# Dummy matmuls between the groups of scores of the first two batches

**Profile.** How to read it: one execution, slowest core, us unless ns; L and a number is a source line. 1 busy time by engine, 2 the same in 40 slices (tenths; PEclk the granted TensorE clock), 3 DMA queues, 4 the chain that set the end, 5 groups by cost and what they waited for, 6 DMA issues and landing times.

```text
span 1387.2 us, 28846 instructions
## 1 busy us (share of the span) xinstructions
PE 1325.5 (96%) x10312; PEld 853.1 (61%) x10312; DVE 951.4 (69%) x1874; ACT 613.8 (44%) x1133; POOL 274.6 (20%) x325
## 2 busy tenths in 40 slices
PE   4779999999999999989999999999999999999997
PEld 3347766666666667665555656665555656665655
DVE  4367777777777777666666666766666676666677
ACT  3466666666666666543333323332333333333321
POOL 4124333444444443240000000000000000000332
PEclk9589999999999999999999999999999999999999
DMA  6422222222222233001000100100010002000222
GB/s 187 103 66 66 66 66 67 65 65 65 65 65 65 65 97 72 13 9 47 0 0 1 45 0 0 45 0 0 0 45 0 0 1 90 0 0 1 76 91 92
DMA packets 81136, 62.33 MB, mean 45 GB/s; under 512 B 6944, under 2 KB 75200, under 8 KB 81088
## 3 DMA queue, kind: packets, MB, share of 16 engines
q1 hardware_dynamic: 81088, 61.69, 16.7%
HBM read 44.72 MB, written 16.81 MB: 44 GB/s over the span
## 4 chain that ended last, share of the span: by engine, by line
PE 83%; DVE 7%; ACT 4%; issue 3%; DMA 1%; POOL 1%; SPq 1%; DVEq 0%; ACTq 0%; POOLq 0%
PE bank L1067 74%; PE bank L1168 3%; PE bank L1132 3%; ACT prob L557 2%; DVE bn L781 1%; PE bank L1203 1%; PE bank L1178 1%; DVE sg_e L856 1%; ACT th_e L537 1%; PE bank L1151 1%; DVE hf_e L861 1%; DVE acc L872 1%; ACT au L566 1%; DVE parts L788 1%; DVE parts L785 1%
## 5 line engine op out<-in xcount | busy, mean ns | idle before, releaser
L1067 PE MATMUL bank<-h2h,gu_h 128*128 (+2 forms) x1280 | 431.2, 337 | 9.1 <-DVE hf_e L861 7.0
L1067 PE MATMUL bank<-h2h,gu_l 128*128 (+2 forms) x1280 | 430.6, 336 | 0.0
L1067 PE MATMUL bank<-h2l,gu_h 128*128 (+2 forms) x1280 | 430.6, 336 | 0.0
L1067 PE MATMUL bank<-dn_h,qst 128*128 128x256 f16 x768 | 209.3, 273 | 0.9 <-issue 0.9
L1007 DVE SCALAR_TENSOR_TENSOR prob<-prob,bank 128x512 f32<-128x512 f32 x192 | 131.4, 684 | 113.6 <-ACT prob L693 113.6
L1067 PE MATMUL bank<-dn_l,qst 128*128 128x256 f16 x768 | 209.3, 273 | 0.0
L1067 PE MATMUL bank<-dn_h,kst 128*128 128x256 f16 x768 | 209.3, 273 | 0.0
L693 ACT ACTIVATE prob<-bank 128x512 f32<-128x512 f32 x192 | 113.4, 591 | 195.9 <-PE bank L1067 195.5
L1067 PEld LDWEIGHTS bank<-h2h,gu_h 128*128 128x128 f16 x1280 | 125.0, 98 | 107.2 <-issue 18.8
L1067 PEld LDWEIGHTS bank<-h2h,gu_l 128*128 128x128 f16 x1280 | 125.2, 98 | 96.4
L1067 PEld LDWEIGHTS bank<-h2l,gu_h 128*128 128x128 f16 x1280 | 125.2, 98 | 80.1
(11 more groups left out here) (140 smaller groups left out, 2025.5 us busy)
## 6 DMA issues: line engine op xcount, KB each, us to landing
qst<-q_scratch SPq DMA_DIRECT2D x96, 64.0 KB, 3.0
kst<-k_scratch SPq DMA_DIRECT2D x96, 64.0 KB, 3.1
xa<-in_x SPq DMA_DIRECT2D x16, 256.0 KB, 3.8
staged<-in_gate_t SPq DMA_DIRECT2D x8, 512.0 KB, 4.0
staged<-in_up_t SPq DMA_DIRECT2D x8, 512.0 KB, 4.9
staged<-in_down_t SPq DMA_DIRECT2D x8, 512.0 KB, 5.8
xr<-in_x SPq DMA_DIRECT2D x16, 256.0 KB, 2.7
residual<-xr SPq DMA_DIRECT2D x16, 256.0 KB, 3.2
```

The source lines that it names most:

```text
L1067: mm = pe.matmul(dst, w, a, start=(i == 0), stop=(i == len(terms) - 1))
```

**Old kernel.**

| | before |
|---|---|
| time, median of 3 | 1385.17 us (1384.95 to 1389.62) |
| span of the profiled execution | 1387.2 us |
| instructions | 28846 |
| TensorE busy | 1325.5 us, 96% |
| VectorE busy | 951.4 us, 69% |
| ScalarE busy | 613.8 us, 44% |
| GpSimd busy | 274.6 us, 20% |

**Reference program.**

```python
h = _layernorm(x) * (1 + ca) + sa                 # modulation of c, per batch
qkv = jnp.einsum('bsd,ed->bse', h, w_qkv) + b_qkv  # 16 heads of 16
scores = jnp.einsum('bhqd,bhkd->bhqk', q, k) / math.sqrt(HEAD_DIM)
probs = jax.nn.softmax(scores, axis=-1)
out = jnp.einsum('bhqk,bhkd->bhqd', probs, v)
x = x + ga * (out @ w_o.T + b_o)
h = _layernorm(x) * (1 + cb) + sb
w = _top_p_weights(softmax(h @ router_w.T), 0.9)
for e in range(8):
    y = (silu(h @ gate_w[e].T) * (h @ up_w[e].T)) @ down_w[e].T
    out = out + y * w[:, e:e + 1]
x = x + gb * out
```

**Patch.** A function `filler(count)` emits `count` matmuls of 128x128 weights by 128x512 float16 columns, both from the weights `wq_h`, into bank 5; nothing reads the result. It does so in the iterations of batches 0 and 1 alone. Calls of it stand between the groups of scores, 32 matmuls in the first half of an iteration and 18 in the second, 100 in all. In the iteration of batch 0 TensorE first waits until the gates, which used bank 5, are ready.

```diff
--- before.py
+++ after.py
@@ -1290,26 +1290,42 @@
                         mm.then_inc(s["rt_done"], 1)
 
 
+                def filler(count):
+
+                    if isinstance(c.n, int) and c.n in (0, 1):
+                        for _ in range(count):
+                            pe.matmul(bank[:, 5, :], wq_h[:, 0, 0:P], wq_h[:, 0, P:P + 512], start=True, stop=True)
+
+                if isinstance(c.n, int) and c.n == 0:
+                    wait(pe, s["gates_ready"], 2)
                 gate_up_piece(0)
                 ln1_transposed()
+                filler(3)
                 scores(c, 2)
                 attention_by_token(0)
+                filler(4)
                 scores(c, 3)
                 attention_by_token(1)
                 gate_up_piece(1)
+                filler(4)
                 scores(c, 4)
                 q_or_k(0)
                 gate_up_piece(2)
+                filler(3)
                 scores(c, 5)
                 q_or_k(1)
                 attention_transposed()
                 gate_up_piece(3)
+                filler(3)
                 scores(c, 6)
                 v()
+                filler(3)
                 scores(c, 7)
                 gate_up_piece(4)
                 output_projection()
+                filler(4)
                 maxima_transposed()
+                filler(8)
                 gate_up_piece(5)
                 if not c.real and a.real:
                     gate_up_piece(6)
```

**Estimate beforehand.** TensorE at the lowered clock was taken to set the pace in batches 0 and 1; terms of -0.3, -2.5, +1.5 and -2.5 us made about -4 us, so 1381 us, 8 in 10 between 1376.5 and 1387.5.

**Outcome.** The kernel needs nearly the same time, 0.2% more.

| | before | after |
|---|---|---|
| time, median of 20 runs each | 1386.42 us (1384.44 to 1389.62) | 1389.45 us (1387.66 to 1391.18) |
| span of the profiled execution | 1387.2 us | 1387.9 us |
| TensorE busy | 1325.5 us | 1336.9 us |
| matmuls | 10312 | 10412 |

The ratio after to before is 1.002, 95% interval 1.0012 to 1.0027: about 2.8 us slower (the medians differ by 3.0). The forecast was 4 us faster.

A forecast was written before the change was run, and what follows sets the result against it.

The forecast's parts named there:

- the time saved at the raised clock pays for the dummies: Batches 0 and 1: 100 dummies, 22 us at full clock, much of it in waits; together about 4 us saved.
- only the stretch up to about 99 us can move the end: Scores and softmax of batches 0 and 1, about 34 to 99 us; what follows runs at full clock without dummies.
- the wait on the gates is free: Before the first dummies of batch 0: waiting costs nothing, since the gates are made by 28.4 us.
- the dummies hold the clock up: Batches 0 and 1, where the clock was 0.50 at 60-70 and 85-95 us: condition for the -4 us sum.
- its way to the slower side: Gap before transposed scores, over 1 us, drops the clock; three 1.3 us groups per batch exposed; about 1393 us.
- the likeliest case: Batches 0 and 1: the dummies keep the clock up, together about -4 us, giving 1381 us.
- Batch 0's scores: Batch 0's scores half: about -0.3 us, first dummies at the low clock, projections at the high one later.
- Batch 0's softmax half: -2.5 us: four weighted values save 3.4, about 1 us of dummies is exposed, the exponentials then bind.
- Batch 1's scores: +1.5 us: early savings of 2.3 pay for 11 dummies, then 0.65 and 0.87 come before the transposed maxima.
- Batch 1's softmax half: Batch 1, second half of the iteration: -2.5 us, the same as batch 0's softmax half.

**Why the prediction was wrong.**

The forecast was 4 us faster, added up from four stretches of batches 0 and 1: a batch's scores half runs from its first scores to its first transposed scores, its softmax half from there to behind its last weighted values. The forecast supposed that the time saved at the raised clock pays for the dummies. That step failed: the kernel became 2.8 us slower, 0.20% (0.12 to 0.27%).

**The main cause.** The dummies cost more where they stand ahead of the work that the chain waits for than the raised clock gives back. Against the second profile of the kernel before (time 1386.19 us, near its median), the changed kernel's profile (1389.57 us) took 1.56 us more in batch 0's scores half, 1.09 less in its softmax half, 2.32 more in batch 1's scores half and 0.53 more in its softmax half: +3.32 us, where the two times differ by 3.38 and the medians by 3.0. With the dummies among the scores alone the kernel was 0.31% slower than before (0.18 to 0.43%); with those of the softmax half and the transfer alone the ratio was 1.0 (0.9989 to 1.0011). With all 100 dummies cut from 512 to 64 columns the loss was gone (0.9999, 0.999 to 1.0009), so it is held time of TensorE and neither the instructions nor the wait on the gates.

**That only the stretch up to about 99 us can move the end: right.** From the second scores group of batch 2 to the end, all profiles took 1288.3 to 1289.1 us.

**That the wait on the gates is free: right.** The first scores of batch 0 started at 32.58 us after and at 33.10 before.

**That the dummies hold the clock up: half right.** From 50 to 85 us it was 1.00 in the changed kernel. In batch 1's softmax half it fell to 0.61 and 0.54 between 86 and 90 us, behind a wait for the maxima's transfer that eight dummies had cut to 1.26 us only. With 13 dummies the wait was 0.18 us and the clock stayed at 1.00. The forecast named this gap as its way to the slower side, but left it out of the likeliest case.

**Batch 0's scores, forecast at -0.3 us: a mis-sized term, +1.0 against the first profile of before and +1.6 against the second.** Eleven dummies stand ahead of the q projection. The first seven ran at the low level, 1.28 and 1.82 us in the chain, the other four at the high one, 0.97; part of them filled waits, and the q projection started 7.45 us behind the first scores instead of 5.13, 2.3 us later. The q and k projections at the high level gave back 2.5 (1.42 us each instead of 2.72 and 2.58), and two more groups of 0.65 us took 1.3 again, part of it in waits: +1.0 us at the seventh group of scores (11.9 us behind the first instead of 10.9), and it stayed so to the end of the half.

**Batch 0's softmax half, forecast at -2.5 us: -2.0 against the first profile, -1.1 against the second.** At the high level without any dummy in it, the half took 11.64 us (run with 13 dummies behind the maxima alone), with them 13.01. So the clock was worth 3.3 us against the first profile's 14.97, low throughout, and 2.5 against the second's 14.10, high for a part of it; the inner dummies took 1.4 of it back.

**Batch 1's scores, forecast at +1.5 us: right in size against the profile that the forecast read (19.26 against 17.75), but that was the dearer course of the kernel before.** It had the clock low until about 71 us, and the forecast let the first eleven dummies be paid by raising it. Profiled again, the kernel before had the high clock by 66.4 us without them and took 16.94 us for this half. With no dummy among the scores and the clock high throughout it took 16.34 us, with 24 of them 19.26: 2.92 us is the full price. The chain shows 1.5 of it as two groups (0.65 us ahead of scores, 0.86 ahead of the transposed maxima); the other 1.4 us are the eleven dummies ahead of q, which waited for GpSimd only 0.79 us without them.

**Batch 1's softmax half, forecast at -2.5 us: the largest mis-sized term, +0.5.** The clock fell in it, three of its dummies ran at the low level (1.36 us), and the five groups behind its first weighted values held the chain for 4.2 us. With the clock kept up by 13 dummies behind the maxima the half took 13.55 us, 1.3 us less, but not the 11.8 that the forecast assumed, and five groups of dummies still held the chain for 3.65 us. No run shows that 11.8 could be had without them: the forecast gave this half the same -2.5 as batch 0's, but here VectorE first splits an expert's weights (2.40 and 1.14 us in the chain) and then does a second layer norm. With no dummies inside and the clock high until about 92 us, TensorE waited 1.36 us for that layer norm and the half took 13.89, the last weighted values being at the low level again (1.81 instead of 1.07 us). Without that it would be 13.15, an estimate from these numbers, and the shortest seen in any kernel was 13.16. So by this estimate some 1.2 us of the 14.33 was to be had from the clock, not 2.5.

**The base.** The kernel before has executions of 1384.2 to 1387.1 us and of 1388.3 to 1389.6 (38 and 27 of the 65 timed). In the 45 of them beside the experiments the two groups part by the granted clock too: its mean over the span was 0.985 to 0.988 in all 25 of the shorter group and 0.981 to 0.983 in all 20 of the longer one. The forecast took its 4 us off 1385.17 us, a time of the shorter group, but read its gains from a profile of the longer one (span 1387.2 us and mean clock 0.983; the listed runs with spans of 1387.0 to 1387.5 took 1388.7 to 1389.2). The two profiles (spans 1387.2 and 1384.5) differ by 2.2 us in the four halves and nowhere behind them, in when the clock rises, so the gains from the clock were too large by about that. Against the profile that the forecast read, the changed kernel is only 1.1 us longer in the four halves (66.73 against 65.59), still 5 us from the forecast. The Trainium skill bears on this in "TensorE: Matmul & The Clock Gate", Part 1: the gate's monitor does not restart with the kernel, and the same kernel shows a different number of slow matmuls from run to run. The two profiles agree with that (0.50 and 0.69 from 60 to 70 us). The same section says that "activity releases the throttle"; the trace after agrees too, with 1.00 where it was 0.50. That activity was not worth its place in the queue here.

**What stays open.** What exactly lets the clock fall: in the changed kernel's profile it fell behind a gap of 1.26 us in batch 1 and not behind one of 1.42 us in batch 0, and with the dummies among the scores taken out it fell behind both. Why an execution of the kernel before takes the dearer course or the cheaper one is not shown either. And a kernel with the high clock from 36 us to 99 us and no exposed dummy was not made; the best, 13 dummies behind the maxima alone, was 0.13% faster than before (0.02 to 0.25%) beside runs that were mostly in the longer group.

**What to carry to other kernels.**

A dummy matmul that keeps TensorE's clock up is free only in a wait that is longer than the dummies in it and that ends by something other than them: here the 13 behind the transposed maxima, hidden in a 3 us transfer, gained 1.8 us against a base that mostly took its dearer course and nothing against the cheaper one, and the 24 per batch among the scores lost 4.3. A higher clock is worth only what the next path leaves: here VectorE's layer norm was ready no sooner. Price each group by the place where it stands, at the level of the clock that it will meet (0.22 or 0.43 us for 512 columns), and ask for every group what waits behind it. And before a saving of a few microseconds is forecast from a stretch with a changing clock, see more than one execution, and take the saving off the time of the execution that was profiled: the base itself moved by 2.2 us there.

**What the runs showed of the hardware.**

- The same program met a different course of the granted clock in different executions: low from about 51 to about 71 us in one profile of the kernel before, and in the other low to 56, high to 59, low to 66. Its times fell into two groups, 1384.2 to 1387.1 and 1388.3 to 1389.6 us, and the longer one had the lower mean clock (0.981 to 0.983 against 0.985 to 0.988).
- The high clock can be lost behind work that has become quicker. With the softmax half of batch 0 at the high level and no dummies in it, TensorE stood idle for 0.90, 0.52, 0.90 and 0.69 us at the exponentials and `au`, then 1.57 us at a transfer, and the clock fell at 62 us, in the next half, where the q projection was done 7.65 us behind the half's start instead of 5.52 with the clock high. In the three profiles with full-width dummies inside that softmax half the clock was 1.00 from 60 us to the end of the next half. There is only one profile without them and with the high clock, so the reason is likely and not shown.
